# A graph attention layer on one core: x W and the column scores by one matmul, shorter rank chains, weights in groups, layer norm beside the last product

### Which function is being tuned?

```python
# X is 2048 x 128, A (adj) 2048 x 2048, W 128 x 128, a 1 x 256
XW = jnp.matmul(X, W)
f = W.shape[1]
s_col = jnp.matmul(XW, a[0, :f])
s_row = jnp.matmul(XW, a[0, f:])
Z1 = jax.nn.leaky_relu(s_row[:, None] + s_col[None, :], negative_slope=0.01)
den = jnp.exp(Z1)
num = jnp.matmul(A, den)
att = jnp.where(num != 0, den / jnp.where(num != 0, num, 1.0), 0.0)
H = jnp.matmul(A, jnp.matmul(att, XW))
out = _layernorm(X + H, axis=-1)
```

### Which lines change?

XW and the column scores come from one matmul of 129 columns per block, in the first eight rank steps. ScalarE sums the comparisons of 11 of the 16 steps, VectorE those of the last five. The placement matmuls wait for each one-hot alone; `values` on GpSimd scales the row numbers by 2 for the row order, so that `fetch_places` is a reduction. Several VectorE steps of the grouping, the ranks of c and the staircase are merged or moved. The weights (exponentials, fp16 copy, low part) are made in four groups of four blocks, one ahead of the main loop and one each at turns 0, 4 and 8; the late batches of den move one turn back. ScalarE's order of casts and logs is another. B is split into fp16 parts ahead of its scatter, as one row of 2x128 fp16 (512 bytes, as before), and loaded back in four parts straight into the operand. The square root of each chunk of the layer norm stands behind that chunk's copy of H, and the transposes of a chunk stand inside the next one's matmuls. The diff, cut:

```diff
-LOGS_AT = {0: 3, 4: 4, 8: 5}
-EXPS_AT = {1: 3, 5: 4, 9: 5}
-LOWS_AT = {2: 3, 6: 4, 10: 5}
-CROW = 8
-WEIGHTS = {n: (2 * (n - 10), 2 * (n - 10) + 1) for n in range(10, NB)}
+LOGS_AT = {1: 3, 5: 4, 9: 5}
+EXPS_AT = {2: 3, 6: 4, 10: 5}
+LOWS_AT = {3: 3, 7: 4, 11: 5}
+WEIGHTS_AT = {0: 1, 4: 2, 8: 3}
+CROW = 9
 AHEAD = 3
 LRING = 3
+OWN = 11
 LAG = 2
...
-SUMS_AT = tuple((0,) if t == 0 else (1, 2) if t == 1 else (t + 1,) if t < NB - 1 else () for t in range(NB))
...
 R = 128
 R2 = 96
...
         HT = rrow
         xs = stage[:, 0:N]
...
-            for g in range(2):
-                sp.dma_start(Bs[:, g * N // 2:(g + 1) * N // 2].rearrange("p (b f) -> p b f", b=NB // 2),
-                             d_b.rearrange("(b p) f -> p b f", p=P)[:, g * NB // 2:(g + 1) * NB // 2, :]).then_inc(S[f"b_in{g}"], 16)
+            for g in range(4):
+                sp.dma_start(B16[:, 4 * g:4 * g + 4, :, :].rearrange("p b d f -> p b (d f)"),
+                             d_b.rearrange("(b p) f -> p b f", p=P)[:, 4 * g:4 * g + 4, :]).then_inc(S[f"b_in{g}"], 16)
             for c in range(NC):
...
-                    pool.wait_ge(S["b0_sb"], 1)
-                if b >= NB // 2 and b % 4 == 0:
-                    pool.wait_ge(S["b_sb"], b // 4 - 1)
+                if b % 4 == 0 and b != 4:
+                    pool.wait_ge(S["b_lo"], max(b // 4, 1))
                 nc.gpsimd.indirect_dma_start(
...
-                for k in range(2 * (b % 8), 2 * (b % 8) + 2):
-                    mm = column_of_c(k) if b < 8 else rows_of_xw(k)
...
+                if b < NB // 2:
+                    rows_of_xw_c(2 * b)
+                    mm = rows_of_xw_c(2 * b + 1)
+                if b == NB // 2 - 1:
+                    mm.then_inc(S["p_xw"], 1)
+                if b == 13:
+                    pe.wait_ge(S["top"], 1)
+                    nc.tensor.transpose(bt[3][0:1, 0:P], top, ident[:, :]).then_inc(S["p_top"], 1)
...
             def place_sorted(i):
 
-                pe.wait_ge(S["hots"], i + 1)
                 for b in range(NB):
+                    pe.wait_ge(S["hots"], i * NB + b + 1)
                     mm = nc.tensor.matmul(bt[1][:, 0:5 * NB], lowhot[:, b, :], moved[:, b, :, :].rearrange("p v h -> p (v h)"),
                                           start=(b == 0), stop=(b == NB - 1))
                 mm.then_inc(S["p_place"], 1)
...
-            pe.wait_ge(S["top"], 1)
-            nc.tensor.transpose(bt[3][0:1, 0:P], top, ident[:, :]).then_inc(S["p_top"], 1)
+            pe.wait_ge(S["xw_sb"], 2)
+            place_sorted(0)
             pe.wait_ge(S["rowtop"], 1)
...
-            place_sorted(0)
             pe.wait_ge(S["rs_ready"], 1)
...
+                if h == 0 and J % 4 == 0:
+                    pe.wait_ge(S["w_lo"], J // 4 + 1)
...
-                    if c == 0 and k % (NB // 2) == 0:
-                        pe.wait_ge(S["blo_done"], k // (NB // 2) + 1)
+                    if c == 0 and k % 4 == 0:
+                        pe.wait_ge(S[f"b_in{k // 4}"], 16)
+                    if c and k == 5:
+                        transpose_back(pe, c - 1)
...
-                if c:
-                    transpose_back(pe, c - 1)
             transpose_back(pe, NC - 1)
...
-            for b in range(NB):
+            for b in range(OWN):
                 act.wait_ge(S["flags"], b + 1)
...
-            act.wait_ge(S["flags_sum"], NB)
-            nc.scalar.copy(stage[:, 0:N], ps[:, 0:4, :].rearrange("p c w -> p (c w)")).then_inc(S["xw_sb"], 1)
+            act.wait_ge(S["ccol_sb"], 1)
+            act.wait_ge(S["flags_sum"], OWN)
+            for n, k, o, bank in ((4, 3, 0, 0), (2, 2, 12, 5)):
+                nc.scalar.copy(stage[:, o * FEAT:(o + n * k) * FEAT].rearrange("p (c k f) -> p c k f", c=n, k=k),
+                               ps[:, bank:bank + n, 0:k * (FEAT + 1)].rearrange("p c (k f) -> p c k f", k=k)[:, :, :, 0:FEAT]
+                               ).then_inc(S["xw_sb"], 1)
...
-            def weights(J):
-
-                nc.scalar.activation(wx[:, J * P:(J + 1) * P], crow[0:R, J * P:(J + 1) * P], ACT.Exp, bias=wbias[0:R, J:J + 1],
-                                     scale=cstt[0:R, 0:1]).then_inc(S["w_exp"], 1)
-
-            for n in range(NB):
+            def weights(g):
+
+                if g:
+                    act.wait_ge(S["d_lo"], g + 2)
+                for j in range(4):
+                    J = 4 * g + j
...
-                    act.wait_ge(S["crow_t"], 1)
-                    nc.scalar.copy(crow[:, :], ps[:, 4:8, :].rearrange("p c w -> p (c w)")).then_inc(S["crow_sb"], 1)
-                if n in WEIGHTS:
...
-                    act.wait_ge(S["xw_out"], 16)
-                    act.wait_ge(S["mask_ready"], 1)
-                    for J in WEIGHTS[n]:
...
+                high_part(n)
+            act.wait_ge(S["crow_t"], 1)
+            nc.scalar.copy(crow[:, :], ps[:, 4:8, :].rearrange("p c w -> p (c w)")).then_inc(S["crow_sb"], 1)
+            high_part(CROW + 1)
+            act.wait_ge(S["crow_sb"], 1)
             act.wait_ge(S["slots_ready"], 1)
             jc = nc.values_load_multi_w_load_instructions(
...
+            for n in range(CROW + 2, NB - 2):
+                high_part(n)
             den_logs(1)
-            for J in range(2 * len(WEIGHTS), NB):
-                weights(J)
+            for n in range(NB - 2, NB):
+                high_part(n)
+            act.wait_ge(S["xw_out"], 16)
+            act.wait_ge(S["mask_ready"], 1)
+            weights(0)
             den_exps(0)
-            act.wait_ge(S["w_exp"], NB)
-            nc.scalar.copy(wgt[0:R, :], wx).then_inc(S["w_hi"], 1)
             den_exps(1)
 
...
+                if t in WEIGHTS_AT:
+                    weights(WEIGHTS_AT[t])
                 if t in LOGS_AT:
                     den_logs(LOGS_AT[t])
                 if t in EXPS_AT:
...
-            for g in range(2):
-                act.wait_ge(S[f"b_in{g}"], 16)
-                nc.scalar.copy(B16[:, 0, g * NB // 2:(g + 1) * NB // 2, :].rearrange("p b f -> p (b f)"),
-                               Bs[:, g * N // 2:(g + 1) * N // 2]).then_inc(S["bhi_done"], 1)
             for c in range(NC):
                 act.wait_ge(S["ht"], c + 1)
                 nc.scalar.copy(HT[:, c * W:(c + 1) * W], bt[c]).then_inc(S["ht_sb"], 1)
-            for c in range(NC):
                 act.wait_ge(S["var"], c + 1)
                 nc.scalar.activation(rstd[:, 4 * c:4 * c + 4], mv[:, 4 * c:4 * c + 4, 1], ACT.Sqrt, bias=epst[:, 0:1]
                                      ).then_inc(S["std"], 1)
...
-                    dve.wait_ge(S["flags_sum"], b - 2)
+                    dve.wait_ge(S["flags_sum"], min(b - 2, OWN))
...
+                if b < OWN:
...
+                    return
                 if m < N:
-                    V.tensor_scalar(fl[:, m:N], rrow[:, m:N], v, None, ALU.is_gt)
-                V.scalar_tensor_tensor(fl[:, b * P:m], rrow[:, b * P:m], v, tri[:, :], ALU.is_gt, ALU.mult
-                                       ).then_inc(S["flags"], 1)
+                    V.tensor_scalar(fl[:, m:N], rrow[:, m:N], v, 0.0, ALU.is_gt, ALU.add, accum_out=above[:, b:b + 1]
+                                    ).then_inc(S["own"], 1)
+                V.scalar_tensor_tensor(fl[:, b * P:m], rrow[:, b * P:m], v, tri[:, :], ALU.is_gt, ALU.mult,
+                                       accum_out=inside[:, b:b + 1]).then_inc(S["flags"], 1)
...
-                    op = V.tensor_scalar(lowhot[:, b, :], ramp16[:, 0:P], place[:, 1, b:b + 1], None, ALU.is_equal)
-                op.then_inc(S["hots"], 1)
+                    V.tensor_scalar(lowhot[:, b, :], ramp16[:, 0:P], place[:, 1, b:b + 1], None, ALU.is_equal
+                                    ).then_inc(S["hots"], 1)
...
-                link(V.tensor_copy(rest2[:, :], s5[:, 1, :]))
-                link(V.scalar_tensor_tensor(rest[:, :], s5[:, 0, :], float(P), rest2[:, :], ALU.mult, ALU.add))
-                V.tensor_scalar(perm[:, i, 0, :], rest[:, :], 2.0, None, ALU.mult)
-                V.tensor_scalar(perm[:, i, 1, :], rest[:, :], 2.0, 1.0, ALU.mult, ALU.add)
-                V.tensor_copy(perm[:, i, 2, :], rest[:, :]).then_inc(S[done], 1)
-                link(V.tensor_copy(rest2[:, :], s5[:, 4, :]))
-                link(V.tensor_tensor(rest2[:, :], s5[:, 3, :], rest2[:, :], ALU.add))
-                V.tensor_tensor(out_col[:, :], s5[:, 2, :], rest2[:, :], ALU.add).then_inc(S[ready], 1)
+                number = s5[:, 0:2, :].rearrange("p v b -> p b v")
+                if i == 0:
+                    with nc.allow_low_precision(reason="whole numbers below 2 ** 12"):
+                        link(V.tensor_reduce(perm[:, 0, 0, :], number, AX.X, ALU.add))
+                    V.tensor_scalar(perm[:, 0, 1, :], perm[:, 0, 0, :], 1.0, None, ALU.add).then_inc(S[done], 1)
+                else:
+                    with nc.allow_low_precision(reason="whole numbers below 2 ** 12"):
```

(122 more changed lines are left out.)

95 lines of the change are left out of this document (45 added, 50 removed).

### Where does the old version spend its time?

One profiled execution on the slowest core, in us unless ns is written; L12 is line 12 of the kernel. 1 busy time (PEld: TensorE's weight loads), 2 busy tenths in 40 slices (PEclk: granted clock), 3 DMA queues, 4 the chain that ended last, 5 costly groups with the idle time before them and its releaser, 6 DMA issues.

```text
span 365.1 us, 4251 instructions
## 1 busy us (share of the span) xinstructions
PE 269.8 (74%) x1277; PEld 136.7 (37%) x1277; DVE 201.6 (55%) x335; ACT 218.9 (60%) x269; POOL 86.0 (24%) x92
## 2 busy tenths in 40 slices
PE   4796210675478899999997989999996306999920
PEld 2586110531123444445453444444442102444410
DVE  0777670897987877976766563444445102010056
ACT  2497263399557889897899987798995102000020
POOL 5401475048887720000000003500000430000000
PEclk9958555788989999999999999999999656999975
DMA  5000699125555730000000000100000431000012
GB/s 143 0 2 23 186 359 414 56 66 145 171 147 186 204 122 0 0 2 0 0 2 0 0 2 14 44 2 0 1 0 2 144 97 46 0 2 0 0 29 86
DMA packets 13873, 24.60 MB, mean 67 GB/s; under 512 B 1696, under 2 KB 8224, under 8 KB 13856
## 3 DMA queue, kind: packets, MB, share of 16 engines
q0 software_dynamic: 5632, 18.88, 15.7%
q1 hardware_dynamic: 8224, 5.50, 5.3%
HBM read 21.23 MB, written 3.15 MB: 67 GB/s over the span
## 4 chain that ended last, share of the span: by engine, by line
PE 51%; DVE 19%; ACT 13%; issue 8%; DMA 3%; another core or an unknown queue 3%; POOL 2%; POOLq 0%; SPq 0%; ACTq 0%; DVEq 0%
PE ps L422 17%; PE ps L467 12%; PE ps L437 10%; DVE A L190 4%; DVE stage L846 3%; ACT stage L578 3%; ACT stage L576 2%; PE ps L331 2%; POOL d_b L294 2%; PE ps L314 2%; PE ps L375 2%; PE ps L388 1%; PE ps L416 1%; DVE D L657 1%
## 5 line engine op out<-in xcount | busy, mean ns | idle before, releaser
L422 PE MATMUL ps<-A,D 128*128 x372 | 87.1, 382 | 0.8 <-issue 0.3
L437 PE MATMUL ps<-stage,xws 128*128 128x512 f32 x128 | 61.1, 600 | 3.5 <-DVE stage L850 3.5
L846 DVE TENSOR_TENSOR stage<-tmp,stage 128x1024 f32<-128x1024 f32 x32 | 39.2, 1225 | 38.6 <-ACT stage L578 35.6
L467 PE MATMUL ps<-A,D 128*128 128x512 f16 x192 | 43.4, 388 | 17.4 <-DVE D L872 17.4
L850 DVE SCALAR_TENSOR_TENSOR stage<-ps,stage 128x1024 f32<-128x1024 f32 x32 | 39.2, 1225 | 24.6 <-ACT stage L585 23.6
L422 PEld LDWEIGHTS ps<-A,D 128*128 x372 | 36.2, 98 | 40.2 <-issue 8.6
L294 POOL DMA_INDIRECT d_b<-crow,ranku x16 | 15.6, 974 | 149.8 <-ACT crow L581 93.5
L585 ACT ACTIVATE stage<-stage,ebias 128x1024 f32<-128x1024 f32 x32 | 36.8, 1148 | 12.7 <-DVE stage L846 11.7
L272 POOL DMA_INDIRECT A<-adjT,perm x31 | 35.4, 1142 | 32.8 <-DVE A L190 18.0
L576 ACT ACTIVATE stage<-ps 128x1024 f32<-128x1024 f32 x32 | 32.6, 1019 | 13.0 <-PE ps L426 12.4
L388 PE MATMUL ps<-A,E 128*128 128x512 f16 x64 | 26.4, 413 | 15.7 <-DVE A L190 15.3
(11 more groups left out here) (169 smaller groups left out, 280.1 us busy)
## 6 DMA issues: line engine op xcount, KB each, us to landing
tmp<-xT SPq DMA_DIRECT2D x4, 256.0 KB, 4.3
d_xw<-stage SPq DMA_DIRECT2D x1, 1024.0 KB, 5.1
xws<-d_b SPq DMA_DIRECT2D x2, 512.0 KB, 4.7
out<-crow SPq DMA_DIRECT2D x4, 256.0 KB, 2.3
A<-adjT,perm POOLq DMA_INDIRECT x31, 5.3
xws<-d_xw,perm POOLq DMA_INDIRECT x16
d_b<-crow,ranku POOLq DMA_INDIRECT x16
stage<-wT SPq DMA_DIRECT2D x1, 64.0 KB, 1.9
```

The lines of the kernel that those rows point to most:

```text
L422: nc.tensor.matmul(num[bank + c], D[:, d, bass.ds(slot, 1), :], A[:, h, bass.ds(k, 1), a, c * W:(c + 1) * W], start=False, stop=False, ski ...
L437: nc.tensor.matmul(bt[2 * h + c], xws[:, J * FEAT:(J + 1) * FEAT], L_t[t % LRING][:, c * W:(c + 1) * W], start=(J == 0), stop=(J == NB - 1 ...
L467: mm = nc.tensor.matmul(bt[c], B16[:, d, k, :], A[:, c // 2, k, a, c % 2 * W:(c % 2 + 1) * W], start=(k == 0 and i == 0), stop=(k == NB - ...
L846: V.tensor_tensor(L, lz[t % 2], L, ALU.subtract).then_inc(S["sub_done"], 1)
```

### How fast was the old version?

| | us |
|---|---|
| median of 3 runs | 369.69 |
| lowest and highest run | 362.08, 370.18 |
| the profiled execution | 366.85 |
| span of its trace | 365.1 |
| TensorE busy | 269.8 (74%) |
| ScalarE busy | 218.9 (60%) |
| VectorE busy | 201.6 (55%) |
| GpSimd busy | 86.0 (24%) |

### Faster or slower?

New time over old: 0.9429, so faster.

| | before, us | after, us |
|---|---|---|
| median (10 runs each) | 370.12 | 343.19 |
| lowest and highest run | 362.08, 376.92 | 340.95, 345.07 |
| span of the profiled execution | 365.1 | 340.9 |

The ratio of after to before is 0.9429, with a 95% interval of 0.9357 to 0.9502. It is taken over fast runs alone, those within 1.5% of the fastest of their kernel, and is therefore not the ratio of the two medians, 0.927. Before the change only two of the ten runs count (362.08 and 365.74 us; the other eight took 369.23 us or more), after it all ten. By this ratio the change makes the kernel faster by 5.0 to 6.4%, some 21 us. Two runs are a thin base, but 37 later runs of the kernel before took 362.28 to 368.32 us, and the longest of the changed kernel took 345.07. The forecast was 350 us, in a range of 340 to 358.

A forecast was written before the change was run, and what follows sets the result against it. It took VectorE as the limit ahead of the loop and TensorE in most turns; 9.5 - 2.5 + 2.3 + 9 = 18.3 us off the profiled 366.85 gave 348.5, named as 350 us, range 340 to 358.

The forecast's parts named there:

- four stretches: Ranking to low parts and low parts to loop, together 9.5 us; the loop, minus 2.5; the tail, 2.3 and 9.
- Layer norm beside H: Tail: layer norm ran wholly after H in four rounds of 3.6 us; three beside H would save 9 us.
- Weights in four groups: Ahead of the loop, VectorE the limit: logs between ScalarE's casts and one weight group instead of four save about 3.5 us.
- What the groups cost in the loop: Turns 0, 4 and 8: exponentials and copy take about 2.3 us, partly hidden by TensorE; 2.5 us charged.
- The second placement: Ahead of the loop: VectorE's 9.79 us idle is something queued behind the gathers; savings before it lost, 3 us kept.
- The other 3 us: After the second placement's release: scales taken earlier and merged staircase steps give another 3 us.
- B split ahead of its scatter: Tail: cast and 1.23 us subtraction go, a 0.7 us subtraction comes, quarter load starts H sooner: 2.3 us saved.
- The strongest way to the other side: Unexplained wait grows or gets another in the loop, moved ScalarE work breaks TensorE's run: 367 us; within 2% 0.06, slower 0.02.

### Why was the prediction right, and where it wasn't?

The prediction summed four stretches to 18.3 us on the profiled execution and named 350 us. The measured median is 343.19 us, with a ratio of 0.9429 to the kernel before (interval 0.9357 to 0.9502), and the span fell by 24.2 us, from 365.1 to 340.9. The direction, the range and three of the four stretches held; by the spans the gain was forecast about 6 us too small, all of it ahead of the loop, where 9.5 us were forecast and 15.8 measured. The single largest cause of the gain is the place of four square roots in ScalarE's order (9.3 us of span). Ahead of the loop two things carry it together: the weights made inside the loop, and a second placement that VectorE read 14.5 us sooner. The second is the step that failed: the prediction held that what the change saves between the two placements is lost.

**Layer norm beside H: right, and the largest single cause.** It was read that the last product's four chunks of layer norm ran one after the other behind H, four rounds of 3.6 us, and that 9 us would go once three of them ran beside it. From H's last copy to the end were 17.10 us before and 7.83 after. With only the square roots put back behind all copies of H, those microseconds were 17.12 again, and the kernel took 350.98 us, against 340.45 for the changed kernel with a padding that moved nothing up to the loop, in the same series. What had held VectorE was not work but ScalarE's order: its first root stood behind the wait for the last chunk of H, as the kernel before shows.

```profile
328.57 0.38 DVE L886 BATCH_NORM_AGGREGATE spare<-spare 128x2 f32<-128x6 f32 x4
...
348.60 1.28 ACT L614 ACT_TABLE_LOAD   x1
...
349.90 0.30 ACT L614 ACTIVATE rstd<-spare,epst 128x4 f32<-128x4 f32 x1
...
350.23 0.18 DVE L889 RECIPROCAL rstd<-rstd 128x4 f32<-128x4 f32 x1 [21.28 <-ACT rstd L614]
```

The first chunk's statistics were ready at 328.95 us, and VectorE then stood idle for 21.28 us. What the prediction didn't name is that ScalarE's table load for the root, 1.28 us, also stood behind H; in the changed kernel it comes at 301.28 us, beside H.

**Weights in four groups: right in kind.** The prediction called VectorE the limit ahead of the loop and gave 3.5 us to the weights and the order of the logs together. For the kernel before that was nearly so: from reading the second placement (63.01 us) to the loop (111.63) VectorE waited 3.4 us, most of it once, for ScalarE's logs.

```profile
85.43 1.22 DVE L783 SCALAR_TENSOR_TENSOR tmp<-tmp 128x1024 f32<-128x1024 f32 x1 [2.06 <-ACT tmp L529]
```

In the changed kernel VectorE comes to this stretch much sooner, and then ScalarE limits it up to 14 us before the loop: VectorE waited 3.92 and 2.17 us for it. With all four groups put back ahead of the loop, the loop began at 103.82 us instead of 95.83, so there the weights are worth 8.0 us; 6.6 of them are the three groups' own time on ScalarE, which VectorE waited out in full (8.76 us instead of 2.17).

**What the groups cost in the loop: right in sum.** 2.5 us were charged; the loop took 169.06 us before and 171.11 after. With the weights ahead of it and the late batches of den a turn sooner, it took 167.59, so the two cost 3.5 us, 1.0 more than charged, and something else gives 1.5 back; no run shows what. Net, moving them gains 4.0 us of span (344.9 to 340.9).

**The second placement: wrong.** The prediction said that VectorE's 9.8 us of idle time ahead of reading it came from something queued behind the gathers, that the shorter chains between the placements would be lost in it, and that its end would move with the gather's start, 3 us. TensorE's matmuls for it had ended at 54.30 us:

```profile
53.05 1.25 PE L357 MATMUL ps<-D 128*128 128x80 bf16 x16 [8.03 <-issue]
```

The first part agrees with the runs this far: with six of sixteen gathers issued and the rest held back, the signal was read 1.1 us after it was waited for, at 54.82 us instead of 63.01. The rest fell: the placement was read at 48.56 us, 14.5 sooner, with no wait. The chains and the earlier start brought the signal (47.7 us by the matmuls' end, 54.3 before) ahead of the window in which signals are late. The window's end doesn't follow the gather either: with the first gather at 40.95, 44.32 and 44.64 us the placement was read at 63.01, 61.91 and 63.59. The other 3 us, for the steps from that reading to the low parts, came (11.20 us before, 8.21 after).

**What that reading was worth: the missing 6 us.** In the changed kernel with VectorE idled for 7.2 us ahead of the second placement, the placement was read at 61.84 us, about where the prediction had put it (60 us). From there VectorE ran to the loop without a wait for any other engine, the limit just as forecast, and the loop began at 102.06 us, 9.6 sooner than in the kernel before, where 9.5 were forecast. Read at 48.56 us, the placement gave another 6.2 us, and that is the size of the error. Of VectorE's 13.3 us no more than that reached the loop, because it then waited for ScalarE, whose copy of the score row had a late signal of its own (5.78 us idle) and came only 7.3 us sooner than before. This rests on single traces. In the times it is less clear: the idled kernel took 346.56 us in the median of four runs, and its ratio of 0.9451 (0.9348 to 0.9554) overlaps the changed kernel's. In the kernel before, freeing the placement by held gathers began the loop 5.0 us sooner in the trace and left the median where it was, 363.90 against 364.57 us.

The 15.8 us ahead of the loop don't split into a sum. With the weights undone alone 7.8 are left, with the early reading undone alone 9.6; each is worth what it is in the presence of the other. The earlier start of the first gather (37.49 us instead of 40.95) can't be credited with its 3.5 us: when a padding of VectorE made it 3.4 us later in the kernel before, the loop began at 110.91 us, 0.7 sooner.

**B split ahead of its scatter: right.** 2.3 us forecast, 2.2 measured, though the agreement to 0.1 is chance. In the four traces of the kernel before and its variants this stretch took 22.35 to 23.36 us, in the seven of the changed kernel and its variants 19.3 to 21.2. Part of the spread goes with TensorE's clock: the last product of the loop's B took 2.73 us before and 3.68 after, at a granted clock of 0.94 and 0.89 in those 16 us, but 1.98 in other traces of both kinds, and two traces with 1.98 took 22.35 and 19.41 us.

**H itself: not foreseen.** It grew by 1.0 us. The first chunk took 12.59 us against 12.00, with a granted clock of 0.84 in its first 13 us against 0.89; with 12.00 to 12.84 us in the kernel before and its variants, and 12.51 to 12.90 in the others, this can't be put down to the change. The other 0.44 is the same in the other traces (the second chunk takes 10.36 us in the kernel before and 10.80 in the changed one): it is the transposes of the third chunk, which came behind H's last matmul before and stand ahead of it now.

The strongest way to the other side was that the unexplained wait grows or gets a companion and eats the gain. Such a wait did appear, on ScalarE, and the gain stood all the same; what the wait costs isn't shown, since holding back the gathers took it away and delayed the casts instead.

### What carries over to other kernels?

Look in the tail for an in-order engine that waits for the last piece of one stage before it does a tiny step for the first piece of the next: four square roots of 0.3 us, moved in the order, were worth 9.3 us. Ahead of a loop, ask who limits the stretch after the change, not only before: VectorE limited it as long as it started late, and once it started 13 us sooner ScalarE did, so that work put off from ScalarE into the loop became worth 8 us. And a chain made shorter next to a large transfer should be judged by its trace, not by its sum: here a signal due 6.6 us sooner was read 14.5 us sooner, and the loop began 6.2 us sooner for it.

### What did the runs show of the hardware?

- Some signals between engines, of TensorE above all, came 4 to 9 us late towards the end of a gather of 8 MB that kept the DMA engines at a share of 0.92 to 1.07 from 54 to 62 us, at some 400 GB/s. In eight traces with unbroken gathers (the kernel before and two variants, the changed kernel and four) a signal of TensorE was due between 54 and 58 us and arrived between 61.9 and 64.9; in the two with gathers held back the wait was 1.1 us. In one more trace VectorE's own step-to-step signals took 1.7 and 2.1 us in the same window instead of 0.2.
- Not all signals are late there: in the changed kernel VectorE's low parts end at 57.99, 59.12 and 60.25 us and release TensorE's next weight loads at 58.09, 59.17 and 60.30, while ScalarE waits for TensorE until 62.67. In the kernel before the DMA engines were nearly as busy from 44 to 50 us (share 0.91 to 1.01, 299 to 377 GB/s), and no trace has a wait of this kind before 50 us.
- What holds the late signals is open. Shifting the programs of VectorE, ScalarE and TensorE by 80, 32 and 64 instructions didn't move them, and no instruction packet passed from 40 to 66 us in seven of the eight traces; GpSimd's program was not shifted.
- A wait instruction on a semaphore that has long been reached costs an idle VectorE about 98 ns: 80 of them took 7.85 us, and 67 in another run 7.20 us. They are not free as padding.
- TensorE's granted clock was 0.50, the lower of its two levels (1.2 GHz), for the whole of 38 to 66 us in the kernel before, in which TensorE was busy for 5.4 of 28 us. In the changed kernel it was 0.50 from 38 to 53 us (busy 7.16 of 15) and 0.99 from 53 to 66, with TensorE at work from 44.94 us on. The Trainium skill (TensorE: Matmul & The Clock Gate, Part 1: The HAM clock gate) says that the clock rises only after the engine has been kept busy; the two traces agree with that.
